# Graph-network kernel on one core: a wait after every eight indirect DMAs, and one-hot blocks by broadcast compares

### Which function is being tuned?

```python
# layer 0: attention with one softmax over all edges
attention = softmax(leaky_relu(h[row] @ a_src + h[col] @ a_dst + a_b), axis=0)
out = segment_sum(attention * h[col], row, N_NODES)
# layer 1: message by a small network of the edge
s = edge_embeddings + x[center] + x[neigh]
theta_edge = silu(silu(s) @ phi_w1 + phi_b1) @ phi_w2 + phi_b2
out = silu(x + segment_sum(x[neigh] * theta_edge, center, N)) @ theta_w + theta_b
# layer 2: mean over the neighbours
agg = segment_sum(x[nbr], tgt, n) / maximum(deg, 1.0)[:, None]
out = relu(x @ Wl + bl + agg @ Wr + br)          # then each row divided by its norm
# layer 3: attention in 4 heads, softmax over the edges of each node, self loops added
w = ex / denom[dst]                              # ex = exp(leaky_relu(...) - amax[dst])
out = segment_sum(h[src] * w[:, :, None], dst, N)
```

### What was edited?

In the spread phase and in layers 1, 2 and 3, GpSimd now stops after every eighth indirect DMA until the eight have landed, and then issues more (in layer 1 after every second group of four). The buffers and the other waits stay. The one-hot blocks of the same four stages are made by one `tensor_tensor` compare, in which both operands are broadcast, for each 16 tiles (spread, layer 2), 8 tiles (layer 3) or 4 tiles (layer 1), in place of one `tensor_scalar` compare for each tile; layer 0 has its own one-hot code. `gathering` is a semaphore that is counted up and that nothing waits for.

```diff
@@ spread phase, gpsimd
                         for t in range(HALF):
                             nc.gpsimd.indirect_dma_start(rows, bass.IndirectOffsetOnAxis(ap=at[:, h, t:t + 1], axis=0),
                                                          st[:, h, t, :], None).then_inc(scattered[h], 16)
+                            if t % FLIGHT == FLIGHT - 1:
+                                pool.wait_ge(scattered[h], 256 * i + 16 * (t + 1))
+                                pool.sem_inc(gathering, 1)
@@
+def compared(nc, c, oh, locs, count):
+
+    return nc.vector.tensor_tensor(oh, bc(c["iota"][:].unsqueeze(1), [P, count, P]), bc(locs.unsqueeze(2), [P, count, P]), ALU.is_equal)
+
+
 def onehot(nc, c, oh, tile0):
 
-    for t in range(HALF):
-        last = nc.vector.tensor_scalar(oh[:, t, :], c["iota"][:], c["loc"][:, bass.ds(tile0 + t, 1)], None, ALU.is_equal)
-    return last
-
-
-def gather_half(nc, pool, table, stage, rows, sem, used):
+    return compared(nc, c, oh, c["loc"][:, bass.ds(tile0, HALF)], HALF)
+
+
+FLIGHT = 8
+
+
+def gather_half(nc, pool, table, stage, rows, sem, used, flown, before=0):
 
     for t in range(HALF):
         nc.gpsimd.indirect_dma_start(rows[:, t, 0:used], None, table, bass.IndirectOffsetOnAxis(ap=stage[:, t:t + 1], axis=0)).then_inc(sem, 16)
+        if t % FLIGHT == FLIGHT - 1:
+            pool.wait_ge(sem, before + 16 * (t + 1))
+            pool.sem_inc(flown, 1)
@@ layer 1, gpsimd
+                    if TG * (j + 1) % FLIGHT == 0:
+                        pool.wait_ge(got[j], 16 * TG * i + 16 * TG)
+                        pool.sem_inc(gathering, 1)
@@ layer 1, vector
-                        for t in range(TG):
-                            col = 4 * (g5 % 4) + t
-                            last = nc.vector.tensor_scalar(oh[:, g5, t * P:(t + 1) * P], c["iota"][:], loc_st[:, g5 // 4, col:col + 1], None, ALU.is_equal)
-                        last.then_inc(hot, 1)
+                        col = TG * (g5 % 4)
+                        compared(nc, c, oh[:, g5].rearrange("p (t k) -> p t k", t=TG), loc_st[:, g5 // 4, col:col + TG], TG).then_inc(hot, 1)
@@ layers 2 and 3, gpsimd
-                    gather_half(nc, pool, c["table"], stage[:, h], rows[:, h], got[h], W)
+                    gather_half(nc, pool, c["table"], stage[:, h], rows[:, h], got[h], W, gathering)
...
-                        gather_half(nc, pool, c["table"], stage[:, h], rows[:, h], got[h], W)
+                        gather_half(nc, pool, c["table"], stage[:, h], rows[:, h], got[h], W, gathering, 256 * i)
@@ layer 3, vector
                 def hot_of(s, first, count, done):
-                    for t in range(first, first + count):
-                        last = nc.vector.tensor_scalar(oh[:, s, t, :], c["iota"][:], loc_st[:, s, t:t + 1], None, ALU.is_equal)
+                    last = compared(nc, c, oh[:, s, first:first + count, :], loc_st[:, s, first:first + count], count)
```

### What does the profiler show before the change?

How to read it: one execution, slowest core, us unless ns; L and a number is a source line. 1 busy time by engine, 2 the same in 40 slices (tenths; PEclk the granted TensorE clock), 3 DMA queues, 4 the chain that set the end, 5 groups by cost and what they waited for, 6 DMA issues and landing times. The chain is left out here.

```text
span 11530.8 us, 141850 instructions
## 1 busy us (share of the span) xinstructions
PE 6042.8 (52%) x36068; PEld 5517.7 (48%) x36069; DVE 6380.9 (55%) x23011; ACT 1814.4 (16%) x3640; POOL 7491.6 (65%) x7814
## 2 busy tenths in 40 slices
PE   0033334444344437878887722232232388888985
PEld 0033333333344436666666522222232388888885
DVE  8942222222777776766676532222222577777775
ACT  3012222222222232222222210000000100000000
POOL 0057777777455537777777637777777277777773
PEclk5566666666666668999998866666666666666665
DMA  3045555554333335555555722222223233333335
GB/s 137 13 129 156 157 157 157 157 157 160 101 91 91 91 84 146 149 147 152 151 146 150 123 79 54 54 54 54 54 54 50 48 107 106 107 107 106 107 107 86
DMA packets 1209299, 1249.74 MB, mean 108 GB/s; under 512 B 265746, under 2 KB 992359, under 8 KB 1209019
## 3 DMA queue, kind: packets, MB, share of 16 engines
q1 hardware_dynamic: 957290, 669.55, 20.4%
q0 software_dynamic: 248832, 577.29, 20.0%
q10 hardware_dynamic: 3024, 1.46, 0.0%
HBM read 842.78 MB, written 404.91 MB: 108 GB/s over the span
## 5 line engine op out<-in xcount | busy, mean ns | idle before, releaser
L979 POOL DMA_INDIRECT buf<-node_rows,buf x3456 | 3347.3, 969 | 1194.4 <-issue 1052.4
L1438 POOL DMA_INDIRECT buf<-node_rows_ln,buf x1728 | 1752.1, 1014 | 560.5 <-issue 496.1
L640 POOL DMA_INDIRECT edge_rows_by_src<-buf x1728 | 1691.4, 979 | 550.7 <-issue 526.4
L993 PE MATMUL psum<-buf 128*128 128x129 f32 x3456 | 644.5, 371 | 1602.0 <-DMA buf<-node_rows,buf 1602.0
L993 PEld LDWEIGHTS psum<-buf 128*128 128x128 f32 x3456 | 626.2, 285 | 1620.3 <-issue 1184.2
L1003 DVE TENSOR_TENSOR agg<-agg,psum 128x129 f32 x864 | 251.4, 291 | 1582.2 <-PE psum L993 1474.6
L1073 POOL TENSOR_SCALAR buf<-buf 128x128 f32<-128x128 f32 x880 | 692.3, 809 | 638.9 <-PE psum L1123 607.0
L1009 PE MATMUL psum<-buf 128*128 128x128 f32 x1728 | 375.3, 375 | 1289.3 <-DVE buf L972 1289.3
L1009 PEld LDWEIGHTS psum<-buf 128*128 128x128 f32 x1728 | 303.1, 199 | 1309.6 <-issue 1309.6
L741 DVE COPY buf<-buf 128x32 int32<-128x32 int32 x108 | 19.9, 184 | 1469.5 <-DMA buf<-records_by_dst 1469.3
L2098 PE MATMUL psum<-buf 128*128 128x5 f32 x3456 | 753.7, 355 | 47.7 <-ACT buf L2075 47.7
(11 more groups left out here) (331 smaller groups left out, 12170.0 us busy)
## 6 DMA issues: line engine op xcount, KB each, us to landing
buf<-edge_rows_by_src SPq DMA_DIRECT2D x114, 1056.0 KB, 7.6
buf<-edge_rows_by_src SPq DMA_DIRECT2D x110, 1024.0 KB
buf<-in_edge_attr SPq DMA_DIRECT2D x864, 128.0 KB
running_weighted_sums<-buf SPq DMA_DIRECT2D x108, 544.0 KB, 3.4
buf<-loc_rows_by_src SPq DMA_DIRECT2D x110, 512.0 KB, 5.7
buf<-loc_rows_by_dst SPq DMA_DIRECT2D x110, 512.0 KB, 5.6
running_sums<-buf SPq DMA_DIRECT2D x108, 512.0 KB, 3.0
buf<-node_rows,buf POOLq DMA_INDIRECT x3456
```

The source lines that it names most:

```text
L640: nc.gpsimd.indirect_dma_start(rows, bass.IndirectOffsetOnAxis(ap=at[:, h, t:t + 1], axis=0), st[:, h, t, :], None).then_inc(scattered[h], 16)
L979: nc.gpsimd.indirect_dma_start(rows[:, t, 0:used], None, table, bass.IndirectOffsetOnAxis(ap=stage[:, t:t + 1], axis=0)).then_inc(sem, 16)
L993: last = nc.tensor.matmul(ps[:, q // 3, (q % 3) * W:(q % 3) * W + width], oh[:, 2 * q + s, :], rows[:, 2 * q + s, 0:width], start=(s == 0) ...
L1438: nc.gpsimd.indirect_dma_start(xn[:, j, t, :], None, table1, bass.IndirectOffsetOnAxis(ap=stage[:, j // 4, at:at + 1], axis=0)).then_inc(g ...
```

### How fast was the old version?

| what | value |
|---|---|
| median of 3 runs (lowest, highest) | 11533.2 us (11526.07, 11536.64) |
| profiled execution: its time, its span | 11532.57 us, 11530.8 us |
| busy: PE, PEld, DVE | 6042.8, 5517.7, 6380.9 us (52%, 48%, 55%) |
| busy: ACT, POOL | 1814.4, 7491.6 us (16%, 65%) |
| mean granted TensorE clock | 0.691 |
| indirect DMAs: first and last issue in spread phase | 672.9 and 2889.7 us |
| the same in layer 1 | 4316.0 and 6626.3 us |
| the same in layer 2 and 3 together | 6768.0 and 11383.3 us |

### What happened to the run time?

Change in run time: +20.7%.

The kernel with the change takes 13907.8 us (median of 8 runs, 13890.84 to 13915.5). The kernel before took 11529.64 us beside it, so the ratio is 1.2066 with a 95% interval of 1.2049 to 1.2083. That is 2378 us more, where 1421 us more were predicted, and above the range of 12700 to 13300 us.

A forecast was written before the change was run, and what follows sets the result against it. POOL's issuing of indirect DMAs was taken as the bound in all four stages. Waits of 734 us (layers 2 and 3), 305 (layer 1) and 432 (spread) make 1471; 11533 + 1471 - 50 = 12954 us, range 12700 to 13300.

The forecast's parts named there:

- That POOL is the bound and the wait is its loss: In all four changed stages POOL's indirect DMAs set the pace, other engines wait for rows; 864 added waits cost 1471 us.
- The strongest way to be faster: The 0.30 us between issues is back-pressure that vanishes after landing: 2075 us go, 1471 come, about 10930 us; chance faster 0.04.
- the price of a wait: At every eighth indirect DMA: 1.7 us in layers 1 to 3, an estimated 2.0 us (432 us) in the spread phase.
- Waking up: Behind each wait, 0.1 us for wake-up and the extra semaphore step, besides the usual 0.30 us before the next issue.
- A quiet landing: Landing of the eighth DMA, 1.6 us from issue end to ScalarE's start, used for the waits of layers 1 to 3.
- 65 us for a slower spread phase: Spread phase writes longer rows beside heavy loads, so its waits were put at 2.0 us; 65 us of the 1421.
- Layer 1's 61.6 us: POOL's existing wait in layer 1, which a slower POOL no longer has: taken off 367 us, leaving 305.
- The compares: Broadcast compares take work off VectorE, off the path, and may end some stretched issues in layer 1: 50 us back in all.

### Why was the prediction wrong?

**The main cause of the measured outcome**: GpSimd paces all four stages by issuing indirect DMAs, one each 1.25 us, and the change makes it idle 864 times until rows that it has just issued have landed. With the waits alone and the compares as before, the kernel took 13902.52 us against 11515.25 us, a ratio of 1.2072 (1.2052 to 1.2092), which is the whole loss (the change has 1.2066). With 859 waits at the same places, for rows issued at least eight DMAs earlier (54 of them for indices already there), it took 11530.3 us, 15 us more than before.

**That POOL is the bound and the wait is its loss: right.** The prediction said that every wait lands on the path in all four stages, and that other engines wait for rows. POOL's idle time in front of the indirect DMAs grew by 2324.5 us, and the span by 2363.5.

**The strongest way to be faster, that the 0.30 us between issues is back-pressure which drained DMAs would end: rightly held unlikely.** Right behind a drained queue the next gap is 0.30 us again (in 21 of layer 2's 216 cases it is even 1.48 us).

```profile
9514.77 0.95 POOL L988 DMA_INDIRECT buf<-node_rows,buf  x1 [2.45 <-DMA buf<-node_rows,buf]
9516.02 0.95 POOL L988 DMA_INDIRECT buf<-node_rows,buf  x1 [0.30 <-issue]
```

**The step that failed: the price of a wait, 1.7 us in the layers and 2.0 us in the spread phase.** It had two parts that were too small. In what follows, a gap is POOL's idle time between every eighth indirect DMA and the next, where it now waits.

- *Waking up, taken as 0.1 us.* The landing of 1.6 us was right in a quiet stretch: in layer 2 it measured 1.66 us. But from there to the next issue it is 0.89 us and not 0.3 + 0.1. Over the ends of all halves of this layer the landing took 1.80 us on average (a few took up to 5.2) and the step behind it 0.97 us. The mean gap in layer 2 is 2.64 us where it was 0.31, so a wait costs 2.33 us there and not 1.7: 0.63 us more, and over 864 waits 544 us, most of it the waking up and some 0.1 to 0.2 us of each the landings that took longer. The trace of before could have told. At the start of layer 2, POOL waits for the first of four copies; its first issue starts 0.51 us after the last copy and 1.03 us after the start of the first:

```profile
6766.98 0.52 ACT L1719 COPY buf<-buf 128x16 int32<-128x16 int32 x4 [5.11 <-PEq L1660]
6768.01 0.95 POOL L979 DMA_INDIRECT buf<-node_rows,buf  x1 [140.72 <-ACT buf L1719]
```

- *A quiet landing, taken for every layer.* Its price was read in layer 2, where no plain DMAs run beside the gathers. In the other stages the queue of plain DMAs works beside the gathers, in bursts. With the waits alone the mean gaps are 2.96 us in the spread phase, 3.46 in layer 1 and 3.69 in layer 3, against layer 2's 2.64; 215 gaps x (0.32 + 0.82 + 1.05) = 471 us. Layer 1 shows such a burst with the change in place (the store of sums and the loads of 512 KB and 1 MB are issued; POOL's next flight lands late):

```profile
6509.82 0.35 SPq L1432 DMA_DIRECT2D running_sums<-buf  x1
6510.38 0.34 SPq L1411 DMA_DIRECT2D buf<-loc_rows_by_src  x1
...
6510.97 0.51 SPq L1408 DMA_DIRECT2D buf<-edge_rows_by_src  x1
...
6516.99 0.95 POOL L1450 DMA_INDIRECT buf<-node_rows_ln,buf  x1 [0.30 <-issue]
6518.02 0.69 DVE L1564 TENSOR_TENSOR buf<-buf 128x512 f32<-128x512 f32 x1 [7.65 <-DMA buf<-node_rows_ln,buf]
...
6521.65 1.19 POOL L1450 DMA_INDIRECT buf<-node_rows_ln,buf  x1 [3.70 <-DMA buf<-node_rows_ln,buf]
```

  VectorE gets the first group of this flight after 7.65 us of waiting, and POOL stands still for 3.70 us. With the waits alone and a quarter of layer 1's edge loads the gap in the middle of a half fell from 4.02 to 2.76 us and the stage got 138 us shorter, so there the bursts are shown. In the spread phase and in layer 3 no run took the plain DMAs away, but the timeline with the waits alone points the same way. In the middle of a half, 106 of each stage's 108 gaps follow plain DMAs issued in the 6 us before, and their means are 3.25 and 4.63 us; the two of each stage that follow none are 2.28 and 2.32 us. Between halves, where hardly any plain DMA is issued just before, the means are 2.69 and 2.77 us, as in layer 2 (2.77).

The two parts make 544 + 471 = 1015 us. The prediction had 65 us for a slower spread phase among its 1421, so with them it would have been 1421 - 65 + 1015 = 2371 us more; 2378 were measured. That they agree so closely is luck, for the gaps are those of the kernel with the waits alone, where they add 2471 us. With the whole change they add 2264 us, the gaps between the other issues 70, and the longer issues 93, while the stretches outside the four stages get 63 us shorter: together the 2364 us by which the span grew. Layer 1's 61.6 us, taken off as already waited, were of the right kind but small beside this; 23.5 us of them stayed.

**The compares: wrong sign.** The prediction took 50 us back, for it read layer 1's mean issue of 1014 ns as stretched by the many small compares. With the broadcast compares alone it was still 998 ns. In the kernel before, 186 issues of layer 1 took 0.2 us or more above the usual 0.94, and none of them lay mostly under a compare; they lay under longer instructions of VectorE, as this one:

```profile
5022.04 0.69 DVE L1551 TENSOR_TENSOR buf<-buf 128x512 f32<-128x512 f32 x1 [0.62 <-DMA buf<-node_rows_ln,buf]
5022.14 1.40 POOL L1438 DMA_INDIRECT buf<-node_rows_ln,buf  x1 [0.30 <-issue]
```

The broadcast compares alone cost 168 us (ratio 1.0144, 1.0128 to 1.0161). One `tensor_tensor` of 2,048 elements took 2.29 us on VectorE, less than the 3.24 us of sixteen `tensor_scalar`s, but an issue beneath it took 2.39 us in place of 0.97. In layer 1, whose compares have 512 elements and take 0.69 us, the stage did get 27 us shorter. The Trainium skill, GPSIMD Engine Reference, section Specifications, says that GpSimd's way to SBUF is shared with VectorE, with contention when a VectorE instruction has two SBUF inputs; the broadcast compare has two, and the trace agrees: the issue beneath it took 2.39 us. No run separates the second input from the length of the instruction. With the waits in place the 168 us don't add: the change took no more than the waits alone (ratios 1.2066 and 1.2072). In the spread phase the longer issues cost 133 us and the gaps of the waits shrank from 2.96 to 2.57 us, 84 us in all; in layer 3 it is 86 us against 127. Why the gaps shrank stays open.

On the landing itself the Trainium skill, DMA: Bandwidth & Descriptors, section Anatomy of one DMA, gives a fixed cost of about 2.0 us that is mostly the confirmation of the last byte. An estimate from it for 128 rows of 528 bytes is 2.2 us; with the waits alone the profile has a median of 2.5 us from issue to landing in layer 2, which is near it, and of 3.1 in layer 1 beside its loads.

### What carries over to other kernels?

Where an engine's own issuing is the bound, a wait for what it has just issued costs the whole round trip each time, and the wake-up with it (here 2.3 us of 10); the same wait one flight of eight later was all but free (ratio 1.0012, 1.0002 to 1.0022). Read the price of a landing in the stage where the wait will stand: what plain DMAs do at that moment belongs to it. And a longer VectorE instruction with two SBUF inputs can cost GpSimd more than many short ones that take VectorE longer.

### What did the runs show of the hardware that was not expected?

- After a wait that really blocks, GpSimd started its next indirect DMA 0.97 us after ScalarE had seen the rows (mean over layer 2's halves; 0.85 to 0.90 in most, 1.26 where the loop turns); between issues without a block, or with a wait already met, the gap is 0.30 to 0.31 us.
- A `tensor_tensor` of 128x2048 fp32 with both inputs in SBUF (2.29 us) held an indirect DMA's issue for 2.39 us in place of 0.97; one of 128x1024 (1.22 us) held some issues to 1.04 to 1.72 us in place of 0.94, and others not at all.
- With the waits alone, a gather of 128 rows (528 bytes each in layer 2, 512 in layer 1) took a median of 2.5 us to land in layer 2, where no plain DMAs run, and 3.1 us in layer 1, where a 1 MB load is issued once for every 16 gathers; with that load cut to 256 KB it was 2.5 us again.
